# Gathering block 3 by row instead of looking it up with one-hot matmuls

**Trace summary.** The page is one execution under the profiler, slowest core; times in us unless marked ns, Lnnn a source line. Parts: engine busy times, 40 slices in busy tenths (PEclk is TensorE's granted clock), DMA queues, the critical chain, the costliest instruction groups (busy, mean ns, idle before and its releaser), DMA issues.

```text
span 235.0 us, 7233 instructions
## 1 busy us (share of the span) xinstructions
PE 224.6 (96%) x3352; PEld 83.5 (36%) x3352; DVE 173.1 (74%) x169; ACT 16.0 (7%) x24; POOL 101.9 (43%) x109
## 2 busy tenths in 40 slices
PE   6999999768999999999999999999999999999994
PEld 3344433323333333343332333333333333333441
DVE  2499737582889888989899799889898899962011
ACT  2401111101010010010100100100100100000111
POOL 0787777777777777777777750000000000000000
PEclk9999999997999999999999999999999999999999
DMA  2638112993142314131413142020300000000000
GB/s 77 184 142 290 30 30 43 282 306 107 27 98 52 112 34 117 28 117 31 120 28 114 31 114 56 38 92 3 92 3 3 0 3 3 3 3 0 0 0 0
DMA packets 8335, 16.52 MB, mean 70 GB/s; under 512 B 2553, under 2 KB 2685, under 8 KB 8306
## 3 DMA queue, kind: packets, MB, share of 16 engines
q1 hardware_dynamic: 4718, 12.14, 15.6%
q0 software_dynamic: 3328, 3.41, 8.0%
q10 hardware_dynamic: 260, 0.51, 0.7%
HBM read 16.06 MB, written 0.00 MB: 68 GB/s over the span
## 4 chain that ended last, share of the span: by engine, by line
PE 75%; POOL 14%; issue 5%; DMA 4%; DVE 1%; SPq 0%; ACT 0%; DVEq 0%
PE t_ps L405 41%; PE z_ps L422 21%; POOL emb L257 14%; PE t_ps L453 6%; PE t_ps L472 3%; PE t_ps L390 3%; DMA emb<-tbl,ids_sb 2%; DMA ids_sb<-ids 2%; DVE z_sb L315 1%; DVE prod L341 0%; PE z_ps L479 0%; SPq L212 0%; ACT y_sb L286 0%; DVEq L322 0%; DVE prod L325 0%
## 5 line engine op out<-in xcount | busy, mean ns | idle before, releaser
L325 DVE TENSOR_TENSOR prod<-t_ps,feat 128x1024 f32<-128x1024 f32 x128 | 151.8, 1221 | 32.5 <-PE t_ps L405 32.3
L405 PE MATMUL t_ps<-feat,k_sb 64*32 64x512 f32 x2048 | 126.3, 594 | 0.0
L257 POOL DMA_INDIRECT emb<-tbl,ids_sb x104 | 101.5, 976 | 35.8 <-issue 31.4
L422 PE MATMUL z_ps<-prod,ones_at 64*32 64x512 f32 x1024 | 68.2, 592 | 0.9 <-DVE z_sb L315 0.9
L405 PEld LDWEIGHTS t_ps<-feat,k_sb 64*32 64x32 f32 x2048 | 37.3, 107 | 66.3 <-issue 65.4
L422 PEld LDWEIGHTS z_ps<-prod,ones_at 64*32 64x32 f32 x1024 | 19.5, 108 | 37.5 <-issue 27.5
L267 ACT ACTIVATE feat<-t_ps 128x512 f32<-128x512 f32 x13 | 7.8, 598 | 149.3 <-PE t_ps L390 149.3
L453 PE MATMUL t_ps<-z_sb,w_sb 128*128 128x512 f32 x32 | 14.3, 599 | 0.0
L390 PE MATMUL t_ps<-ident,emb 128*128 128x128 f32 x52 | 9.0, 297 | 4.7 <-DMA emb<-tbl,ids_sb 4.2
L390 PEld LDWEIGHTS t_ps<-ident,emb 128*128 128x128 f32 x52 | 5.7, 146 | 15.3 <-issue 9.3
L453 PEld LDWEIGHTS t_ps<-z_sb,w_sb 128*128 128x128 f32 x32 | 5.9, 190 | 8.4 <-issue 8.1
(11 more groups left out here) (35 smaller groups left out, 45.9 us busy)
## 6 DMA issues: line engine op xcount, KB each, us to landing
k_sb<-k_tiles SPq DMA_DIRECT2D x16, 512.0 KB, 4.3
emb<-tbl,ids_sb POOLq DMA_INDIRECT x104, 2.6
z_sb<-dense_z SPq DMA_DIRECT2D x4, 256.0 KB
w_sb<-w SPq DMA_DIRECT2D x4, 256.0 KB
z_sb<-tbl SPq DMA_DIRECT2D x4, 250.0 KB
w_sb<-w SPq DMA_DIRECT2D x1, 512.0 KB
w_sb<-tbl ACTq DMA_DIRECT2D x2, 250.0 KB
ids_sb<-ids SPq DMA_DIRECT2D x1, 64.0 KB, 4.7
```

The source lines that it names most:

```text
L257: pool.indirect_dma_start(emb[:, n, t, EMBED * i:EMBED * (i + 1)], None, tables[f], bass.IndirectOffsetOnAxis(ap=ids_sb[:, t, f:f + 1], ax ...
L325: nc.vector.tensor_tensor(prod[:, g % P_SLOTS, :, :], t_ps[:, FILL["group", g] % T_SLOTS, :, :], row_fields, ALU.mult).then_inc(p_made, 1)
L405: last = nc.tensor.matmul(t_ps[a:a + 32, FILL["group", g] % T_SLOTS, side, :], k_sb[at, g, a:a + 32], feat[at, col, :], start=True, stop=T ...
L422: last = nc.tensor.matmul(z_ps[a:a + 32, i, :], ones_at[half, 31 - at:63 - at], prod[half, g % P_SLOTS, side, :], start=(at == 0), stop=(a ...
```

**Starting point.**

| | before |
|---|---|
| median of 3 runs | 234.85 us (234.74 to 235.85) |
| profiled execution | 236.87 us, span 235.0 us |
| TensorE matmul busy | 224.6 us (96%) |
| VectorE busy | 173.1 us (74%) |
| GpSimd busy | 101.9 us (43%) |
| 104 indirect DMAs, L257 | 101.5 us, 976 ns each |
| 48 look-up matmuls recorded, L375 | 7.7 us |
| 16 one-hot operations recorded in `prod`, L306 | 5.7 us |

**Computes.**

```python
e = jnp.stack([tbl_0[ids[:, 0]], ..., tbl_31[ids[:, 31]]], axis=1)   # 512 x 32 x 64
p = e[:, ROW_IDX]                  # 496 pairs of fields
q = e[:, COL_IDX]
z = jnp.einsum('bne,hne,bnh->bn', p, kernel, q)
h = jnp.concatenate([z, dense_ctx], axis=1)          # 512 x 512
h = jnp.maximum(h @ W_top1 + b_top1, 0.0)
h = jnp.maximum(h @ W_top2 + b_top2, 0.0)
y = h @ W_top3
```

**Change tried.**

`SHORT` loses fields 13 and 16, which were block 3; `LOOKED_UP` becomes [0, 2], and block 3 joins `GATHERED` between blocks 1 and 4. Its look-up ahead of group 3, its VectorE preparation and its table loads go. It is now transposed ahead of group 2, with eight more indirect DMAs (112 in all). The assignment of fields to blocks (`FIELD_AT`) follows.

```diff
-SHORT = [3, 6, 9, 10, 13, 16]
+SHORT = [3, 6, 9, 10]
 LONG = [f for f in range(FIELDS) if f not in SHORT]
-FIELD_AT = SHORT[0:2] + LONG[0:2] + SHORT[2:6] + LONG[2:]
-LOOKED_UP = [0, 2, 3]
+FIELD_AT = SHORT[0:2] + LONG[0:2] + SHORT[2:4] + LONG[2:]
+LOOKED_UP = [0, 2]
 GATHERED = [k for k in range(NK) if k not in LOOKED_UP]
...
 for g, (k, j) in enumerate(GROUPS):
-    FILLS += [("block", n) for n in range(4, NK) if g == FIRST_GROUP[n] - F_LEAD]
+    FILLS += [("block", n) for n in range(3, NK) if g == FIRST_GROUP[n] - F_LEAD]
...
-        rest2 = sb("rest2", [TP, 2, ROWS * EMBED])
...
-        table = [w1_sb[0:TP, 0:2, :], z_sb[0:TP, 0:2, :], z_sb[0:TP, 2:4, :]]
+        table = [w1_sb[0:TP, 0:2, :], z_sb[0:TP, 0:2, :]]
...
             if fill < T_SLOTS:
-                eng.wait_ge(ids_short_made, fill + 1)
+                eng.wait_ge(ids_short_made, min(fill + 1, len(LOOKED_UP)))
...
                 n = LOOKED_UP.index(k)
-                if first == 0 and n == 2:
-                    pe.wait_ge(f_copied, LOOKED_UP[0] + 1)
...
             for g in range(NG):
-                if g == 3:
-                    look_up_fields(LOOKED_UP[2], 0, len(STEPS))
-                for k in range(4, NK):
+                for k in range(3, NK):
                     if g == FIRST_GROUP[k] - F_LEAD:
                         transpose_fields(k)
                 contract(g)
```

More of the change, by code:

```diff
@@ L132, in dlrm_tower @@
         w2_sb = sb("w2_sb", [P, M1, HID2])
-        table = [w1_sb[0:TP, 0:2, :], z_sb[0:TP, 0:2, :], z_sb[0:TP, 2:4, :]]
-        rest = [w1_sb[0:TP, 2:4, :], w2_sb[0:TP, :, :].rearrange("p (i a) n -> p i (a n)", i=2), rest2]
+        table = [w1_sb[0:TP, 0:2, :], z_sb[0:TP, 0:2, :]]
+        rest = [w1_sb[0:TP, 2:4, :], w2_sb[0:TP, :, :].rearrange("p (i a) n -> p i (a n)", i=2)]
         one_hot = [prod[0:TP, 0:4, :, :].bitcast(BF16).rearrange("p a b (i n) -> p (a b) i n", i=2),
-                   prod[0:TP, 4:8, :, :].bitcast(BF16).rearrange("p a b (i n) -> p (a b) i n", i=2),
-                   feat[0:TP, NK - ROWS:NK, :].bitcast(BF16).rearrange("p a (i n) -> p a i n", i=2)]
+                   prod[0:TP, 4:8, :, :].bitcast(BF16).rearrange("p a b (i n) -> p (a b) i n", i=2)]
         parts = [[upper_half(table[n]), upper_half(rest[n]), part3[n]] for n in range(len(LOOKED_UP))]
```

**Effect.** The kernel now needs 4.6% more time.

The changed kernel takes 246.73 us (median of 4 runs, 245.58 to 248.48), the kernel before 235.35 us beside it (234.74 to 236.79). The recorded ratio is 1.0462, 95% interval 1.0383 to 1.0541 (the two medians alone give 1.048). The profiled execution after took 245.58 us with a span of 243.8 us, 8.8 us more than the 235.0 us of before. It is the shortest of the four; the others have spans of 244.6 to 246.7 us.

A forecast was written before the change was run, and what follows sets the result against it. GpSimd's gathers bound the first 60 us, after which TensorE runs without a gap and carries any loss to the end. Block 7's delay of 6.8 us, added to the time before, gave 241.6 us; range 239.8 to 243.6 us.

The forecast's parts named there:

- The main cause, foreseen: GpSimd's gather queue: eight gathers ahead of block 4, one every 1.25 us, make every block from 4 on about 10 us later.
- The work taken off TensorE and VectorE is worth nothing: Block 3's look-up and preparation: the freed TensorE time falls into waits and buys nothing.
- Block 7 is transposed 6.8 us later: Block 7's transposes on TensorE: they wait for gathers that land at 70.9 us, against 64.10 us before.
- I take 6.8 us: The whole kernel: block 7's delay of 6.8 us, carried to the end, gives 241.6 us.
- That gain: GpSimd's early gathers: without VectorE's third preparation they may run up to 1.5 us ahead.
- The correction that was worked out and not taken: Weight loads stretch block 5's landing to 5.9 us, slow groups follow: block 7 at 72.5 us, 8.4 us late.
- the chosen case: Block 7 waits on TensorE for its gathers, there at 70.9 us; six groups before it take about 8.3 us.

**Why the direction was right and the size was wrong.**

**The main cause, foreseen.** GpSimd's queue of gathers bounds the early part of this kernel, and the change put eight gathers, one every 1.25 us, ahead of all blocks from 4 on. With eight more gathers into a spare tile, and nothing else changed, the kernel before took 247.21 us; the changed kernel took 246.73 us. With block 3's gathers left out of the changed kernel it took 236.73 us beside 236.61 us of before. The order of groups follows the blocks, so TensorE can't run ahead of the queue. The last block that a delay still reaches is block 7: from its transposes to the end every traced kernel here took 170.9 to 171.1 us. It was transposed at 64.10 us before and at 72.83 us after, 8.73 us later, and the traced executions are 8.71 us apart (236.87 and 245.58 us).

**The work taken off TensorE and VectorE is worth nothing: right.** The run without block 3's gathers shows it, 236.73 against 236.61 us with one look-up fewer. The way was partly another than the one told: TensorE ran ahead, thereby started the weight loads 3.5 us sooner, and they fell on an earlier block's last gather, whose landing took 7.54 us. With the weight loads moved to a later chunk in the kernel before, look-up kept, TensorE waited for the gathers at block 7 (0.18 us, transposed at 60.05 us), so less work ahead of it could not have brought block 7 sooner; the look-up and the gathers left out together with late loads was not run.

**The step that failed: "Block 7 is transposed 6.8 us later", and then "I take 6.8 us".** The whole forecast was this shift of block 7, added to the time before: 241.6 us. It set a block 7 free of any disturbance, at 70.9 us, against the 64.10 us of the kernel before. Those are not alike. In the kernel before block 7 had been held as well: block 6's last gather took 5.82 us to land beside the weight loads, and the groups after the wait ran slow. With the weight loads moved behind a later chunk, that landing took 2.38 us, the kernel before came to block 7 at 60.05 us and took 233.04 us; the changed kernel with the same edit came to it at 69.64 us and took 242.91 us. Like against like, the change costs 9.6 us at block 7 with the loads out of the way, or 8.73 us with the loads in both. The issues alone say nearly that: block 7's last gather went from 58.17 to 66.82 us, 8.65 us, which is eight gathers (9.98 us) less 1.3 us by which the early gathers run faster now. That gain had been put at up to 1.5 us, rightly.

**The correction that was worked out and not taken.** The prediction also summed the case in which the weight loads meet block 5's last gather: block 5 at 54.1 us, six slow groups, six at full pace, block 7 at 72.5 us. The trace has 53.95 us, 10.41 us, 8.47 us and 72.83 us. So block 7 did not wait for its gathers, as the chosen case had it, but for TensorE. This case should have been the likely one: the loads start behind group 7, block 4's transposes stand ahead of group 6, and block 4 was to come eight gathers later by the same sum. The weight loads were issued from 45.60 us and block 5's last gather at 46.85 us; it took 7.06 us to land where the median is 2.5. With the loads moved, block 5 came at 49.39 instead of 53.95 us.

The Trainium skill, "DMA: Bandwidth & Descriptors", section "Queues, rings and completion order", says that each DMA engine goes round the queues it has work for, a packet at a time. The trace agrees as far as it goes: the gather of about 33 KB landed inside the stretch that the plain loads filled (DMA share 0.99 to 1.01), but 4.6 us later than the median (7.06 less 2.5).

**A base that did not fit the shift.** Even that case gives only 243.3 us, 3.5 us short of the median. The forecast added a shift read in one traced execution to a median, 234.85 us, while that execution took 236.87 us, 2.0 us more. The miss of 5.1 us (246.73 less 241.65) is made up of these 2.0 us, of 1.9 us by which block 7 came later than was set (72.83 less 70.9), and of 1.15 us by which the traced execution of the changed kernel lies below its median. From like to like, 236.87 plus 8.73 is 245.6, and the trace has 245.58 us.

**The clock, counted too low.** After waits of 4.95 and 6.27 us the granted clock of TensorE was 0.50, the 1.2 GHz level. The six groups after block 5 took 10.41 us, and 8.48 us when matmuls of zeros filled the wait and the clock stayed at 1.00; the chosen case had no slow groups. Before the change it was so once, behind the wait of 2.94 us: the next six groups took 10.05 us, with a granted clock of 0.75 from 52 to 56 us and 0.82 from 56 to 60 us. The Trainium skill, "TensorE: Matmul & The Clock Gate", section "HAM oscillation — how this bites in real kernels", tells of a wait for a DMA after which the next tiles start at the low clock; the trace agrees, with 0.50 behind the waits for blocks 4 and 5. The first long wait has a second effect: the chunk that leads the weight loads was issued 5.96 us after block 4's transposes began (39.27 to 45.23 us), and 3.43 us after them in the run with filled waits (41.98 to 45.41 us). What that shift of the loads cost, no run shows.

**What stays open.** The medians differ by 11.4 us beside the first runs of before. The traces account for 8.7 us of it; the rest is that the traced execution of before lies 1.5 us above its median (236.87 and 235.35 us) and that of the changed kernel 1.15 us below its own. Why executions of one kernel differ is not shown. The spans of the changed kernel's runs go from 243.8 to 246.7 us with mean clocks of 0.956 to 0.972; less the 171.0 us behind block 7, that puts block 7 at 72.8 to 75.7 us, an estimate, as only the shortest was traced. Filling two waits with matmuls gave a median of 244.34 us, so the clock is a likely part of it, but one of those runs (245.71 us) lies above the shortest of the changed kernel (245.58 us), the intervals overlap, and it is not shown.

**What to carry to other kernels.**

Where one engine issues gathers in the order of use, price a new gather by its place in that queue and by the spacing of issues, and compare issue times with issue times, not an undisturbed arrival with a measured start that already contains a delay. A bulk load released by compute progress moves with the compute: ask onto which small, urgent transfer it falls next. Here moving the tower's weights five chunks later gave 1.1% to the kernel before (0.9891, 0.9816 to 0.9966). And add a shift read in a trace to the time of the traced execution, and not to a median of others.

**What the runs showed of the hardware that was not expected.**

A gather moves about 33 KB (3.68 MB in 112), and the time of one from issue to landing went from a median of 2.5 us to 7.06, 7.54 and 8.48 us in three kernels, and to 5.49 and 5.82 us in two more, when the 2.56 MB of the tower's weights were loaded beside it. One such landing held TensorE for 6.27 or 7.24 us. Filling waits with matmuls of zeros kept the granted clock at 1.00 from 36 to 60 us, but block 7 stayed at 72.76 us in the run that was traced, since block 5's last gather landed later.
